# Two scattering transfers in flight from GpSimd, with three smaller moves beside it

**Trace summary.** How to read it: one execution, slowest core, us unless ns; L and a number is a source line. 1 busy time by engine, 2 the same in 40 slices (tenths; PEclk the granted TensorE clock), 3 DMA queues, 4 the chain that set the end, 5 groups by cost and what they waited for, 6 DMA issues and landing times.

```text
span 1197.8 us, 22507 instructions
## 1 busy us (share of the span) xinstructions
PE 923.4 (77%) x6345; PEld 766.0 (64%) x6345; DVE 645.4 (54%) x1309; ACT 500.3 (42%) x1215; POOL 666.3 (56%) x593
## 2 busy tenths in 40 slices
PE   3346877687988689996989758897968777965994
PEld 3345666576757577785768645686757665754873
DVE  5773142441257588896979998686851401210222
ACT  4443533244533363745544425644352333422432
POOL 2656445545578775345777466355755455455552
PEclk9998868788999899998998979889996978887997
DMA  8823212442214321143011121222322123522663
GB/s 268 244 60 76 54 43 56 106 97 57 55 50 104 94 51 38 26 95 94 30 45 47 49 71 54 49 50 65 52 54 58 47 67 71 132 84 68 172 172 115
DMA packets 170488, 96.44 MB, mean 81 GB/s; under 512 B 137712, under 2 KB 154406, under 8 KB 169604
## 3 DMA queue, kind: packets, MB, share of 16 engines
q1 hardware_dynamic: 152420, 59.29, 21.2%
q0 software_dynamic: 17952, 35.71, 9.7%
HBM read 25.77 MB, written 52.35 MB: 65 GB/s over the span
## 4 chain that ended last, share of the span: by engine, by line
PE 38%; issue 15%; DVE 12%; DMA 9%; POOL 9%; another core or an unknown queue 8%; SPq 5%; ACT 4%; POOLq 0%; ACTq 0%; DVEq 0%
PE bank L973 15%; PE bank L956 11%; POOL x_sorted L582 7%; DMA x_sorted<-hl,slots_all 5%; PE bank L858 2%; PE bank L967 2%; SPq L469 2%; PE bank L844 1%; POOL y_pairs L599 1%; ACT h_f L760 1%; PE bank L871 1%; DVE prod L1160 1%; DVE prod L1171 1%; PE bank L797 1%
## 5 line engine op out<-in xcount | busy, mean ns | idle before, releaser
L599 POOL DMA_INDIRECT y_pairs<-y_sb,tile_ids x305 | 357.0, 1170 | 338.3 <-issue 228.9
L760 ACT ACTIVATE h_f<-bank,b_cols 128x256 f32<-128x256 f32 (+1 forms) x736 | 264.9, 439 | 454.3 <-PE bank L956 268.2
L582 POOL DMA_INDIRECT x_sorted<-hl,slots_all x256 | 300.6, 1174 | 178.4 <-issue 89.5
L973 PE MATMUL bank<-w_sb,h_f 128*128 x2440 | 358.6, 302 | 14.5 <-ACT h_f L760 10.0
L973 PEld LDWEIGHTS bank<-w_sb,h_f 128*128 128x128 f32 x2440 | 320.2, 209 | 36.2 <-issue 19.4
L956 PE MATMUL bank<-xsT,w_hl 128*128 128x256 f16 (+1 forms) x2208 | 264.4, 270 | 56.1 <-issue 24.4
L956 PEld LDWEIGHTS bank<-xsT,w_hl 128*128 x2208 | 199.7, 104 | 94.0 <-issue 67.9
L1425 DVE TENSOR_TENSOR y_sb<-bank,tile_ids 128x256 f32<-128x256 f32 (+1 forms) x184 | 68.9, 376 | 346.7 <-remote 150.8
L967 PE MATMUL bank<-b_hl,ones_b 64*128 x184 | 50.4, 274 | 78.2 <-DVE y_sb L1425 61.2
L967 PEld LDWEIGHTS bank<-b_hl,ones_b 64*128 64x128 f16 x184 | 17.2, 94 | 120.7 <-issue 118.1
L1206 DVE TENSOR_TENSOR prod<-score,qkv 128x2304 f32<-128x2304 f32 x32 | 81.6, 2550 | 0.2
(11 more groups left out here) (159 smaller groups left out, 841.9 us busy)
## 6 DMA issues: line engine op xcount, KB each, us to landing
y_in<-y_pairs SPq DMA_DIRECT2D x28, 512.0 KB
x_sorted<-no_rows SPq DMA_DIRECT2D x7, 720.0 KB
y_pairs<-y_sb,tile_ids POOLq DMA_INDIRECT x305
x_sorted<-hl,slots_all POOLq DMA_INDIRECT x256
x_sorted<-no_rows SPq DMA_DIRECT2D x56, 72.0 KB
x_sb<-in_L_attn_x SPq DMA_DIRECT2D x3, 1024.0 KB, 6.5
out<-x_sb SPq DMA_DIRECT2D x3, 1024.0 KB
xsT<-x_sorted SPq DMA_TRANSPOSE x184
```

The source lines that it names most:

```text
L582: pool.indirect_dma_start(out=x_sorted[p], out_offset=bass.IndirectOffsetOnAxis(ap=slots_all[:, at:at + 1], axis=0), in_=hl[:, c % 2, i // ...
L599: pool.indirect_dma_start(out=y_pairs, out_offset=bass.IndirectOffsetOnAxis(ap=tile_ids[:, t.n % IDS, i, 0:1].bitcast(U32), axis=0), in_=y ...
L760: ins = act.activation(h_part(t, b)[:, k, :], bank[h_banks.uses[u][0]][:, k * t.slots:(k + 1) * t.slots], ACT.Gelu, bias=b1_cols[:, bass.d ...
L973: ins = pe.matmul(into[:, half, :], h_part(t, c // t.per)[:, c % t.per, half * P:(half + 1) * P], w2_flat[:, bass.ds((e * HC + c) * D, D)] ...
```

**Old kernel.**

| | before |
|---|---|
| time, median of 3 runs (lowest to highest) | 1189.9 us (1186.2 to 1193.54) |
| the profiled execution: its time / its span | 1199.57 us / 1197.8 us |
| busy: PE, PEld, DVE, ACT, POOL | 923.4, 766.0, 645.4, 500.3, 666.3 us |
| PE in 40 slices, tenths busy | 3346877687988689996989758897968777965994 |
| DMA in 40 slices, tenths busy | 8823212442214321143011121222322123522663 |
| DMA in the first two slices | 268 and 244 GB/s |
| the chain that ended last | PE 38%; issue 15%; DVE 12%; DMA 9%; POOL 9%; another core or an unknown queue 8%; SPq 5%; ACT 4% |
| mean granted TensorE clock | 0.896 of full speed |

**Computes.**

```python
def ffn(x):                                    # x: [8192, 128]; 8 experts, hidden 512
    scores = softmax(x @ Wg + bg)              # [8192, 8]
    probs, idx = top_k(scores, 2)
    h = gelu(einsum('nd,edh->enh', x, W1) + b1)
    eo = einsum('enh,ehd->end', h, W2) + b2
    return sum over the 2 chosen experts of probs * eo

def attention(x):                              # 16 heads of 8, each row sees itself and up to 8 rows before it
    ...                                        # softmax over at most 9 scores, values summed, then @ Wo

x = x + 0.5 * ffn(layernorm(x))
x = x + attention(layernorm(x))
x = x + 0.5 * ffn(layernorm(x))
```

**Change tried.** Every indirect DMA of GpSimd, rows and results in one count, waits until the second one before it has landed (the fourth one before it in the first group). To wait for single transfers, rows use four semaphores in turn, and results one for each half of a tile. The spare block of the next part is cleared after the fifth tile of the current part is loaded, not at the start. For group 1 the gates are added chunk by chunk, and one such step moves earlier in VectorE's order. The bias matmul contracts over 128 partitions in place of 64; the added ones are zero in `b2_hl`.

```diff
-BURST = 4
+ROW_RING = 4
+IN_FLIGHT = 2
+FIRST_IN_FLIGHT = 4
...
 DVE_ORDER = (
-    "rrrrrrrhrrrhrrhhrrrrrrrrrrrhhrrrrrrrhhrhrrrrrrhhhrrrrrererreeeehhhh...
+    "rrrrrrrhrrrhrrhhrrrrrrrrrrrhhrrrrrrrhhrhrhrrrhhrrrrrrrererreeeehhhh...
...
-        b2_hl = sb("b2_hl", [2 * B2_LO, E * D], F16)
-        ones_b2 = sb("ones_b2", [2 * B2_LO, P], F16)
+        b2_hl = sb("b2_hl", [P, E * D], F16)
+        ones_b2 = sb("ones_b2", [P, P], F16)
...
-            sp.wait_ge(pool_step, POOL_STEPS)
-            for p in range(NP):
+            def clear_spare(p):
                 sp.dma_start(x_sorted[p][E * REGION[p]:, :].rearrange("(p n) c -> p n c", p=P),
                              no_rows[:].to_broadcast([P, SPARE, ROW // 2])).then_inc(tails_cleared[p], DMA)
+
+            sp.wait_ge(pool_step, POOL_STEPS)
+            clear_spare(0)
...
                     load_x(t)
+                    if t.at == LOADS and t.p + 1 < NP:
+                        clear_spare(t.p + 1)
                     yield
...
+            landings = []
+
+            def let_land(in_flight):
+                if len(landings) >= in_flight:
+                    pool.wait_ge(*landings[-in_flight])
+                carry_waits(pool)
+
             def scatter_rows(f, g):
                 q, p = f * G + g, PART_OF[f * G + g]
                 pool.wait_ge(slots_ready, q + 1)
                 for c in range(Q):
                     pool.wait_ge(hl_ready, Q * q + c + 1)
-                    carry_waits(pool)
                     for i in range(2 * JQ):
                         at = g * (J * 2) + c * (2 * JQ) + i
+                        n = (q * Q + c) * (2 * JQ) + i
+                        let_land(IN_FLIGHT if q else FIRST_IN_FLIGHT)
                         pool.indirect_dma_start(
...
-                            in_=hl[:, c % 2, i // 2, i % 2, :], in_offset=None).then_inc(rows_scattered[c % 2], DMA)
-                        if f and (i + 1) % BURST == 0:
-                            pool.wait_ge(rows_scattered[c % 2], q * SCATTERS + (c // 2 * (2 * JQ) + i + 1) * DMA)
-                            carry_waits(pool)
-                            if i + 1 < 2 * JQ:
-                                yield
+                            in_=hl[:, c % 2, i // 2, i % 2, :], in_offset=None).then_inc(rows_scattered[n % ROW_RING], DMA)
+                        landings.append((rows_scattered[n % ROW_RING], (n // ROW_RING + 1) * DMA))
+                        if f and i + 1 == JQ:
+                            yield
                     yield
 
             def scatter_y():
...
-                    carry_waits(pool)
                     for i in range(t.halves):
+                        let_land(IN_FLIGHT)
                         pool.indirect_dma_start(
...
-                        ).then_inc(y_scattered[t.ring], DMA)
+                        ).then_inc(y_scattered[t.ring][i], DMA)
+                        landings.append((y_scattered[t.ring][i], y_moves(t.ring, i, t.n + 1)))
...
-                              .to_broadcast([2 * B2_LO, t.halves, D]), start=True, stop=False)
+                              .to_broadcast([P, t.halves, D]), start=True, stop=False)
...
                 for q in range(2 * G):
-                    yield from subtract_high(q, 0)
-                    yield from subtract_high(q, 1)
-                    yield from add_gates(q, 0)
-                    yield from add_gates(q, 1)
-                    for c in range(2, Q):
+                    together = 2 if q != 1 else 0
+                    for c in range(together):
+                        yield from subtract_high(q, c)
+                    for c in range(together):
+                        yield from add_gates(q, c)
+                    for c in range(together, Q):
                         yield from subtract_high(q, c)
                         yield from add_gates(q, c)
```

More of the change, by code:

```diff
@@ L78 @@
 DVE_ORDER = (
-    "rrrrrrrhrrrhrrhhrrrrrrrrrrrhhrrrrrrrhhrhrrrrrrhhhrrrrrererreeeehhhheerrrrherererrrerrereeeeerrrrerererrerhhhee"
+    "rrrrrrrhrrrhrrhhrrrrrrrrrrrhhrrrrrrrhhrhrhrrrhhrrrrrrrererreeeehhhheerrrrherererrrerrereeeeerrrrerererrerhhhee"
     "eeeppehheeppeppepeeeeeehheeeeeeaaaaahaeaaahhheaeaeaaeaaeaaeaeaeppeaaheaeaeppeppeapeaaaahaaeaaaaaeaaaaahaaeaaaa"
@@ L186, in macaron, with y_moves @@
     tile_of_unit = [t.n for t in ALL_TILES for _ in range(t.halves)]
-    def y_moves(ring, n):
-        return DMA * sum(t.halves for t in ALL_TILES[:n] if t.ring == ring)
+    def y_moves(ring, half, n):
+        return DMA * sum(t.ring == ring and half < t.halves for t in ALL_TILES[:n])
     x_sorted = [nc.dram_tensor(f"x_sorted{p}", [SLOTS[p], ROW // 2], F32, kind="Internal").ap() for p in range(NP)]
@@ L356, in macaron @@
         slots_ready = sem("slots_ready")
-        rows_scattered = sems("rows_scattered", 2)
+        rows_scattered = sems("rows_scattered", ROW_RING)
         plan_ready = sem("plan_ready")
@@ L383, in macaron @@
         y_ready = sem("y_ready")
-        y_scattered = sems("y_scattered", 4)
+        y_scattered = [sems(f"y_scattered{r}_", 2) for r in range(4)]
         ids_loaded = sems("ids_loaded", IDS)
@@ L392, in macaron @@
         POOL_STEPS = 21 + NP
-        SCATTERS = J * DMA
+        CHUNK = 2 * JQ // ROW_RING * DMA
         def sums_before(g, c):
@@ L461, in rows_sorted @@
                 sp.wait_ge(plan_ready, p + 1)
-                for r in range(2):
-                    sp.wait_ge(rows_scattered[r], (PASS[p] * G + PARTS[p][-1] + 1) * SCATTERS)
+                for r in range(ROW_RING):
+                    sp.wait_ge(rows_scattered[r], (PASS[p] * G + PARTS[p][-1] + 1) * Q * CHUNK)
             def load_x(t):
@@ L471, in load_x @@
                 if t.n >= IDS:
-                    sp.wait_ge(y_scattered[t.ring], y_moves(t.ring, t.n - IDS + 1))
+                    for h in range(ALL_TILES[t.n - IDS].halves):
+                        sp.wait_ge(y_scattered[t.ring][h], y_moves(t.ring, h, t.n - IDS + 1))
                 sp.dma_start(tile_ids[:, t.n % IDS, 0:t.halves],
@@ L493, in load_y @@
                     for s in range(4):
-                        sp.wait_ge(y_scattered[s], y_moves(s, FIRST[p] + HT[p]))
+                        for h in range(2):
+                            sp.wait_ge(y_scattered[s][h], y_moves(s, h, FIRST[p] + HT[p]))
                 for c in range(C):
@@ L506, in load_last @@
                     for s in range(4):
-                        sp.wait_ge(y_scattered[s], y_moves(s, NT))
+                        for h in range(2):
+                            sp.wait_ge(y_scattered[s][h], y_moves(s, h, NT))
                     sp.wait_ge(attn_added, G * CH)
@@ L671, in highs @@
                         if q or c >= 2:
-                            act.wait_ge(rows_scattered[c % 2], q * SCATTERS + c // 2 * (2 * JQ * DMA))
+                            for r in range(ROW_RING):
+                                act.wait_ge(rows_scattered[r], (q * Q + c - 1) * CHUNK)
                         act.copy(hl16[:, c % 2, :, :, 0:D], xn_at[q][:, c * JQ:(c + 1) * JQ, :].rearrange("p j (o d) -> p j o d", o=1)
@@ L1422, in take_y @@
                     if t.n >= 4:
-                        dve.wait_ge(y_scattered[t.ring], y_moves(t.ring, t.n))
+                        for h in range(ALL_TILES[t.n - 4].halves):
+                            dve.wait_ge(y_scattered[t.ring][h], y_moves(t.ring, h, t.n))
                     dve.wait_ge(ids_loaded[t.n % IDS], (t.n // IDS + 1) * DMA)
```

**Outcome.** The kernel now needs 0.6% more time.

The kernel after takes 1197.8 us (median of 42 runs, 1190.51 to 1207.71) and the kernel before 1189.99 us (42 runs, 1182.33 to 1198.66). The ratio is 1.006, with a 95% interval of 1.0043 to 1.0077: about 8 us slower, where 38 us faster was forecast. A run more than 1.5% above the fastest of its kernel counts as slow, and every ratio here is of the fast runs alone.

The account below looks back on a forecast made before the run. The prediction took TensorE in the expert stages to be bound by the transposing loads that feed it. It summed 1190 - 48 + 10 = about 1152 us, with 1110 to 1200 us in 8 of 10 cases.

Parts of the forecast that it names:

- The step that read the stall: Expert stages: 8% of the chain, about 96 us on an unnamed queue, read as transposing loads standing behind queued scatters.
- half of the 96 us as coming back: 48 us: Expert stages: two scatters in flight recover 48 us, mostly from long first-pass pieces, some from shorter second-pass ones.
- The pace: GpSimd's scatters: with two in flight, an estimated 1.8 to 2.9 us each, against 1.27 us from issue to issue.
- some 5 us: GpSimd's row scatters: a run of eight rows takes some 5 us longer with two in flight.
- The landings that the sum took from the chain: Row scatters: landings of 2.34 to 4.56 us, from which the pace with two in flight was estimated.
- 10 us: Result scatters: results behind a slowed run of rows come later, counted as 10 us lost.
- The small moves: Group 1's gates and wider bias matmul: nothing; spare blocks leaving the start: 5 us gained at most, about as much lost later.
- The stated way to the other side: Expert stages: landings nearer 4.56 us make GpSimd the limit, about 1260 us; slower by over 1% given 0.14.

**Why the prediction was wrong.**

**What decided.** The limit of two scatters in flight is two changes with opposite signs. With all else as in the kernel after, the kernel took 1186.7 us with GpSimd's old pace (no wait in the first pass and for results, one after every four rows in the second), 1174.3 us with the limit on row scatters alone (-12 us), 1198.7 us with it on result scatters alone (+12 us), and 1197.8 us with it on both in one count, as the change has it. On top of the limit on rows, the one on results costs 1197.8 - 1174.3 = 23.5 us, and that is the main cause of the slower time: results wait for landings, so slots of the four-tile result ring come free late, and VectorE and then TensorE wait. In the last two parts VectorE waited 79.9 us for landings of results in the kernel after, 77.1 us with only results limited, 12.8 us with the old pace and 16.3 us with only rows limited; TensorE waited for VectorE there 51.6, 47.6, 31.1 and 21.4 us. The directions are clear of noise (the ratios to the kernel before are 0.9966, 0.9835 and 1.008, and their intervals do not overlap), the sizes less so: the run with rows alone limited has four times, from 1164.4 to 1183.5 us, and without the slowest its gain would be 16 us and the cost on top 27 us.

**The step that read the stall** failed in its mechanism. The prediction took 96 us of an unnamed queue on the chain for transposing loads that stand behind scatters already queued. TensorE waited 11.9 us for such loads in the whole kernel before. The longest unnamed piece, 15.02 us, was a wait for TensorE's own completion: three engines started together at 242.64 to 242.79 us, two of them on a signal for matmuls modelled to end at 230.03 us. That it goes with scatters was right, though not with their number step by step: 50 completions came over 3 us late with the old pace, 57 with four scatters in flight, 2 with two in flight. The Trainium skill, on the page "Perfetto Trace Analysis", section "Tensor Engine Instruction (MATMUL, LD_WEIGHTS)", says that the end of a matmul in the profile is an estimate and that the semaphore is pushed only once PSUM has acknowledged the writes; this trace agrees that the modelled end is not the signal, and shows 12.6 us between the two. What holds the signal back no run here shows.

**The step "half of the 96 us as coming back: 48 us"** failed with it. The share of the unnamed queue on the chain did go from 8% to 0%, but a share of a chain is no saving: at the VectorE instruction that writes the results, 150.8 us of unnamed waits became 148.9 us of waits for results' landings. With rows alone limited the chain kept its 8%, and the kernel was faster; with results alone limited it had 3%, and the kernel was slower. What the limit on rows gave was 12 us.

**The pace** was right as a rate at its low end and mis-sized as a cost. Predicted were 1.8 to 2.9 us for each scatter; row scatters that follow each other stand 1.81 us apart (median, past the first group) in the kernel after and 1.26 us before. A run of eight rows with nothing between them took from its first issue to its eighth 12.3 us in the first pass (9.5 us before) and 13.2 us in the second (12.6 us before, with a wait after four), so 0.6 to 2.8 us longer, where some 5 us were said. The landings that the sum took from the chain are borne out: the shortest pieces of row landings there are 2.26 us. The Trainium skill, on "DMA: Bandwidth & Descriptors", section "Anatomy of one DMA — SWDGE (gpsimd) path", gives about 2.0 us and the bytes at 436 GB/s; for the 128 rows of 576 bytes that makes an estimated 2.2 us, and the trace agrees at its lower end, with pieces of up to 5.8 us in the kernel after. But the "10 us" for results that come later was the term to look at: it is 23.5 us. I priced the delay of a run of rows, and left out that results wait for each other too, in the last two parts, where few or no rows are left. The sum as measured is -12 + 23.5, about +11 us, for the limit and about -3 us, not to be told from nothing, for the rest. That 1197.8 us lies inside the stated 1110 to 1200 us is owed to the width of the range, not to its reasons.

**The small moves** were rightly counted as nothing. The wide bias matmul alone gave 1185.3 us against 1191.0 us of the kernel before in the same comparison (ratio 0.9967, interval 0.993 to 1.0004), and together with the spare blocks and the gates 1186.7 us (0.9966, 0.9931 to 1.0001). The first transposed load did not start sooner with six spare blocks gone from the start: 84.6 us before, 85.3 us with only the small moves, 87.8 us in the kernel after.

**The stated way to the other side**, GpSimd as the limit at 2.9 us a scatter and 1260 us, named the engine but not the place. Its number does not follow from its terms either: 561 scatters at 2.9 us would need about 1,630 us. GpSimd did not get slower as a whole (it was idle before its scatters for 510 us, 517 us before); it waited at other moments.

**Open** is what a late completion costs by itself, and what holds it. Limiting results alone took them from 50 to 30 and the kernel got slower; limiting rows alone took them only to 42 and it got faster. So their count does not explain the 12 us that the limit on rows gave, and why pausing rows helps is not settled. One hint stands in the trace of the kernel before: its three latest groups of signals (12.6 to 13.8 us late, at 160.2, 242.5 and 294.2 us) each came 2.2 to 2.5 us after GpSimd's last scatter instruction had ended, in a pause of 4 to 12 us. That fits signals held while scatters run, but GpSimd may have paused only because it waited for the same results.

**What to carry to other kernels.**

A limit on transfers in flight is to be set for each stream by what waits behind it: here holding back rows, which are needed only when their part is complete, gave about 12 us, and holding back results, whose ring of four tiles is soon needed again, cost 23.5 us on top. And before a share of the chain is counted as a gain, look at what the same instruction will wait for next; if another wait ends just behind, the share changes its name and the time stays.

An unnamed release is to be settled before it is priced: which engines start at that very moment, and on whose signal, is in the trace.

**What the runs showed of the hardware that was not expected.**

TensorE's completion signals were recorded up to 13.8 us after the modelled end of their matmuls in the kernel before, and up to 18.3 us with only results limited. They came in groups (signals of two different matmul lines within 0.24 us), and the waiting engines did start only then. 50 and 51 signals were over 3 us late with the old pace of rows and results, 57 with four in flight, 42 and 30 with only rows or only results limited to two in flight, 2 with both. The shape of the bias matmul made no difference (45 with 128 rows on the kernel before, 3 with 64 rows on the kernel after).

Four scatters in flight were slower, 1223.1 us, than both two (1197.8 us) and the old pace (1186.7 us). The limit of four almost never held GpSimd (24 us of waits for a landing of the same kind), while the wait for a whole run of four rows that it replaced had held it for 51.1 us in the kernel before, in the second pass alone. That this lost wait makes the difference is likely and not shown.
